# A recommender on one core: third-layer weight slabs two to a place, seven slabs held for the last rows, seven extra matmuls

## The chip, the core and the metric

The kernel runs on one core of a Trainium2 chip. The metric is device time in microseconds (us) of one execution. The engines are TensorE (PE; its weight loads are PEld), VectorE (DVE), ScalarE (ACT), GpSimd (POOL) and SyncE (SP, which only issues transfers here). DMA transfers are issued by SP, ACT and POOL.

## What is computed

For each of 512 samples, 26 fields of 8 table rows of 64 numbers are fetched and summed per field, which gives 1664 features. Three residual layers and a sigmoid follow, all in float32:

```python
pooled = emb_table[x].sum(axis=2)            # x: (512, 26, 8), table: (125000, 64)
feat = pooled.reshape(x.shape[0], -1)        # (512, 1664)
for w1, b1, w2, b2 in layers:                # hidden widths 1024, 1024, 512
    h = jax.nn.relu(feat @ w1 + b1)
    feat = jax.nn.relu(h @ w2 + b2 + feat)
return jax.nn.sigmoid(feat @ lin_w + lin_b)
```

## The kernel before

The samples go in six tiles of 128, 128, 128, 64, 32 and 32 (`TILES`, line 27). Layers are numbered n = 0, 1, 2, and each has two products: p = 2n multiplies features by `w1`, p = 2n + 1 multiplies the hidden units by `w2`. The three `w2` stay on chip (`w2_n_sb`). `w1` does not: for every tile it is loaded again in 13 slabs of 128 rows, 512 KB each for n = 0 and 1 and 256 KB for n = 2.

**Rows.** POOL issues 820 gathers (line 481), one after the other, tile by tile, 128 table rows each, into `rows`, a ring of columns. A chunk is 128 features: 16 gathers in a tile of 128 samples, 8 in the tile of 64, and 4 in the tiles of 32, where four lookups lie side by side on the partitions. A tile has 13 chunks; the last tile's last chunk is the last four gathers. DVE adds up each chunk when it has landed (`add_rows`, line 488), in program order with its other work, which is to add the residual to the features (`add_features`, line 512). `REDUCED` (line 32) says how many chunks of the next tile DVE adds before the features of layer 0, 1, 2 and after them; for the step from one tile of 32 to the next it is `[3, 4, 3, 0]`.

**The first product.** TensorE turns each chunk (`turn_bags`, line 658), ACT copies it to the features (`copy_bags`), and TensorE multiplies it with its slab (`step`, line 741). In the last tile chunks come in units of 4, 4, 2, 1, 1, 1 (`LAST_BAG_UNITS`). In `arrive` (line 720), ahead of chunk 8 it turns chunk 10, ahead of chunk 10 it turns chunk 11, and ahead of chunk 12 chunk 12 itself; each turn waits until DVE has added that chunk. The multiplication by `lin_w` of the tile before (`multiply_last`) and its last turns lie among these steps. All of this is one program order on TensorE.

**Slabs.** SP issues all 234 slab loads in the order of their use (`USES`, lines 436 to 459). `lay_out_homes` (line 246) gives each one a place: 7 or 8 `slots` of 1024 columns, parts of the ring `rows` once it is no longer needed (`EARLY_AREAS`, `LATE_AREAS`), and a `SPARE` part of `by_batch` from the tile before the last on. The last tile's slabs of n = 2 lie in `w2[0]`, which is free after its last use. A place goes round: ahead of a load SP waits until the slab that lay there has been multiplied (`slabs_used`, counted by TensorE). A slab of n = 2 takes a place of its own though it is half as wide. In the tiles of 128, SP also fetches single table rows between slabs (`fetch_rows`).

**After the last chunk** there is only the last tile left: the product p = 1, then p = 2 to 5, each with copies, turns and bias or residual between, `lin_w`, the sigmoid, and the store.

## Time and profile before

| | |
|---|---|
| three executions | median 1072.74 us (1072.57 to 1074.39) |
| profiled execution, its own time | 1074.11 us |
| its span (first to last instruction) | 1072.2 us, so 1.9 us lie around it |
| mean granted TensorE clock | 0.821 of 2.4 GHz |
| busy: POOL, TensorE | 774.0 us, 571.0 us |
| POOL's gathers | 3.45 to 1027.0 us |
| from the last gather's end to the end of the span | 45.2 us |

Times in the rows are us from the start of the span. A row in order of time gives start, busy time, engine, line, operation, what is written and read, and the count; in brackets stands how long the engine sat idle before, and what released it. Each float32 matmul shows as two records. The granted clock is 1.00 at 2.4 GHz and 0.50 at 1.2 GHz.

### The profile page before, as it was taken

The page shows a single profiled execution, that of the slowest core. Times are in us where ns is not written, and L with a number is a line of the kernel's source. Part 1 is how long each engine was busy: PE and PEld are TensorE (multiplying, and loading weights), DVE is VectorE, ACT ScalarE, POOL GpSimd, SP SyncE. Part 2 cuts the span into 40 slices and gives each one's busy share as a digit, 9 for nine tenths or more (in the row PEclk, how much of TensorE's full clock was granted, in tenths as well). Part 3 has the DMA queues.
Part 4 walks back from the last instruction along what each step waited for, and adds up shares of the span by engine and source line. Part 5 has one row for each costly group of instructions (what it writes and reads, how often), then busy time and mean ns, then how long its engine had stood idle before and what let it go on. Part 6 is the DMA issues. An engine that isn't in the chain of part 4 may idle for free.

```text
span 1072.2 us, 14565 instructions
## 1 busy us (share of the span) xinstructions
PE 571.0 (53%) x3845; PEld 322.5 (30%) x3845; DVE 128.8 (12%) x156; ACT 136.9 (13%) x420; POOL 774.0 (72%) x824
## 2 busy tenths in 40 slices
PE   0000304005999912102799960300599998998688
PEld 0000101002546501001345630100254654457455
DVE  0100101001012111010020220100101120111111
ACT  0000000000212300000121220000021232232312
POOL 6777777777777777777777777777777777777720
PEclk9999956556999965655899995655699999999979
DMA  9942311132262531311443613131236257779893
GB/s 360 392 120 28 105 29 27 27 105 75 76 213 74 176 106 29 106 28 31 121 142 98 222 28 106 27 107 27 72 99 203 59 201 255 249 272 344 306 348 130
DMA packets 66312, 148.13 MB, mean 138 GB/s; under 512 B 20327, under 2 KB 20470, under 8 KB 66230
## 3 DMA queue, kind: packets, MB, share of 16 engines
q1 hardware_dynamic: 36220, 103.09, 26.7%
q0 software_dynamic: 26240, 26.92, 12.4%
q10 hardware_dynamic: 3770, 17.19, 4.2%
q8 instruction: 31, 0.51, 0.2%
q14 instruction: 51, 0.42, 0.1%
HBM read 147.13 MB, written 0.00 MB: 137 GB/s over the span
## 4 chain that ended last, share of the span: by engine, by line
POOL 68%; issue 23%; PE 7%; DMA 1%; ACT 0%; DVE 0%; POOLq 0%; ACTq 0%
POOL rows L481 67%; PE acc L746 6%; POOL slot L481 1%; DMA rows<-table,idx_all 1%; PE turned L687 1%; PE acc L706 0%; DMA idx_all<-idx 0%; ACT by_batch L560 0%; DVE bags L507 0%; ACT hidden L568 0%; POOLq L327 0%; PE lin_ps L792 0%; PE turned L673 0%; DVE feat L515 0%; PE turned L695 0%
## 5 line engine op out<-in xcount | busy, mean ns | idle before, releaser
L481 POOL DMA_INDIRECT rows<-table,idx_all x808 | 762.5, 944 | 249.1 <-issue 244.9
L746 PE MATMUL acc<-slot,feat 128*32 128x128 f32 (+4 forms) x1404 | 251.2, 404 | 37.0 <-ACT feat L552 33.0
L746 PE MATMUL acc<-w_sb,hidden 128*128 128x416 f32 (+3 forms) x1280 | 241.0, 439 | 8.6 <-ACT hidden L573 5.2
L675 PE MATMUL turned<-consts,bags 128*128 128x128 f32 x39 | 10.5, 406 | 436.8 <-DVE bags L507 419.1
L746 PEld LDWEIGHTS acc<-slot,feat 128*32 128x32 f32 (+2 forms) x1404 | 132.2, 154 | 132.1 <-issue 81.2
L507 DVE TENSOR_REDUCE bags<-rows 128x128 f32<-128x1024 f32 (+2 forms) x75 | 90.8, 1228 | 536.4 <-DMA rows<-table,idx_all 536.4
L746 PEld LDWEIGHTS acc<-w_sb,hidden 128*32 128x32 f32 (+2 forms) x1280 | 118.9, 146 | 102.7 <-issue 79.0
L675 PEld LDWEIGHTS turned<-consts,bags 128*128 128x128 f32 x39 | 6.4, 198 | 444.7 <-DVE bags L507 329.5
L515 DVE TENSOR_TENSOR feat<-turned,feat 128x384 f32<-128x384 f32 (+4 forms) x72 | 31.8, 446 | 359.2 <-PE turned L687 326.0
L552 ACT ACTIVATE feat<-turned 128x512 f32<-128x512 f32 (+4 forms) x23 | 9.1, 398 | 453.3 <-PE turned L675 426.2
L560 ACT ACTIVATE by_batch<-acc 128x416 f32<-128x416 f32 (+4 forms) x88 | 39.5, 448 | 182.0 <-PE acc L746 180.1
L589 ACT ACTIVATE feat<-feat,params 128x128 f32<-128x128 f32 x117 | 38.8, 391 | 71.4 <-DVE feat L515 69.6
L687 PE MATMUL turned<-consts,by_batch 128*128 128x128 f32 x224 | 41.7, 286 | 11.5 <-ACT by_batch L560 11.0
L687 PEld LDWEIGHTS turned<-consts,by_batch 128*128 128x128 f32 x224 | 28.2, 143 | 46.5 <-issue 26.0
L573 ACT ACTIVATE hidden<-turned,params 128x128 f32<-128x128 f32 x60 | 17.4, 367 | 30.9 <-PE turned L687 30.9
L597 ACT ACTIVATE feat<-feat,params 128x64 f32<-128x64 f32 (+1 forms) x78 | 18.2, 323 | 0.0
L552 ACT ACT_TABLE_LOAD x1 | 1.3, 1283 | 117.8 <-issue 117.8
L481 POOL DMA_INDIRECT slot<-table,idx_all x12 | 11.3, 942 | 3.7 <-issue 3.7
L746 PE MATMUL acc<-rows,feat 128*32 128x128 f32 (+2 forms) x240 | 13.1, 306 | 0.8 <-ACT feat L583 0.6
L792 PE MATMUL lin_ps<-feat,params 128*1 128x128 f32 (+2 forms) x156 | 13.1, 242 | 0.0
L583 ACT ACTIVATE feat<-feat 128x384 f32<-128x384 f32 (+2 forms) x18 | 7.5, 416 | 30.1 <-DVE feat L515 30.1
L792 PEld LDWEIGHTS lin_ps<-feat,params 128*1 128x1 f32 x156 | 10.3, 87 | 2.2
(25 smaller groups left out, 79.6 us busy)
## 6 DMA issues: line engine op xcount, KB each, us to landing
slot<-w SPq DMA_DIRECT2D x138, 512.0 KB
slot<-table SPq DMA_DIRECT2D x960, 0.2 KB
slot<-w SPq DMA_DIRECT2D x58, 256.0 KB
w_sb<-w ACTq DMA_DIRECT2D x2, 6656.0 KB, 38.7
rows<-table,idx_all POOLq DMA_INDIRECT x808, 2.5
slot<-table ACTq DMA_DIRECT2D x576, 0.2 KB
rows<-w SPq DMA_DIRECT2D x14, 512.0 KB, 8.4
w_sb<-w ACTq DMA_DIRECT2D x1, 3328.0 KB, 60.2
```

The source lines that it names most:

```text
L481: nc.gpsimd.indirect_dma_start(place, None, table_d, bass.IndirectOffsetOnAxis(ap=idx_all[:, chunk.index + g:chunk.index + g + 1], axis=0) ...
L507: nc.vector.tensor_reduce(bags[:, k, :].rearrange("p (f d) -> p f d", f=FPC), gathered.rearrange("p (f l d) -> p f d l", f=FPC, d=DIM), AX ...
L515: nc.vector.tensor_tensor(features, turned_ap, residual, ALU.add).then_inc(unit_added, 1)
L552: nc.scalar.activation(feat_of(tile)[:, begin:begin + count], bag_bank(tile, u)[:, 0:count * tile.m].rearrange("p (k b) -> p k b", k=count ...
L560: nc.scalar.activation(by_batch[:, b.first:b.first + b.width], sum_of(tile, p, s)[:, 0:b.width], ACT.Copy).then_inc(bank_copied, 1)
L573: last = nc.scalar.activation(hidden[:, b.base + i, :], turned[u % 2][:, i * P:(i + 1) * P], ACT.Relu, bias=params[:, at:at + 1])
L589: last = nc.scalar.activation(feat[:, k], feat[:, k], ACT.Relu, bias=params[:, B2[n] + k:B2[n] + k + 1])
L597: last = nc.scalar.activation(residual[:, k], feat[:, k], ACT.Identity, bias=params[:, B2[n] + k:B2[n] + k + 1])
L675: last = nc.tensor.transpose(out, bag, ident)
L687: last = nc.tensor.transpose(turned[u % 2][:, i * P:(i + 1) * P], by_batch[:, at:at + P], ident)
L746: last = nc.tensor.matmul(sum_of(tile, p, s)[j * m:(j + 1) * m, 0:blocks[s].width], source[:, k], weights[:, column:column + blocks[s].width],
L792: last = nc.tensor.matmul(lin_ps[0:1, 0:m], params[:, LIN_W + k:LIN_W + k + 1], feat_of(tile)[:, k], start=at == 0, stop=at == FC - 1)
```

## The change

1. `lay_out_homes`: slabs of n = 2 lie two to a place, except the last tile's. The first takes a place, the second goes into the other half (columns 512 on) of the place that the first took, and the place is free again after both. A slab has a home of place and half, with a semaphore for each, and `used_before` leaves out the sibling in the same place.
2. `AHEAD = 6`: ahead of the seventh slab of the last tile's n = 1, SP waits until the last chunk of rows has landed. Seven slabs of n = 1 lie behind that, and then those of n = 2.
3. `BUSY`: in the last tile's first product, TensorE executes matmuls whose result is not used (128x128 identity by 512 columns of `w2[1]`, into `acc[0]`): 1 ahead of chunk 10, 3 ahead of chunk 11, 3 ahead of chunk 12, each before that chunk's `arrive`.
4. `REDUCED` for (32, 32) goes from `[3, 4, 3, 0]` to `[3, 4, 2, 0]`: the last tile's chunk 9 is added after the features of layer 2 of the tile before, no longer ahead of them.

```diff
--- before.py
+++ after.py
@@ -30,7 +30,7 @@
 
 
 REDUCED = {(128, 128): [0, 2, 2, 1], (128, 64): [0, 4, 4, 1], (64, 64): [0, 3, 2, 0], (64, 32): [0, 6, 4, 1],
-           (32, 32): [3, 4, 3, 0]}
+           (32, 32): [3, 4, 2, 0]}
 REDUCED_IN = [REDUCED[pair] for pair in zip(TILES, TILES[1:])] + [[0] * 4]
 REDUCED_BEFORE = [0] + [sum(r) for r in REDUCED_IN[:-1]]
 
@@ -38,6 +38,9 @@
 BAG_UNITS, LAST_BAG_UNITS = [4, 4, 4, 1], [4, 4, 2, 1, 1, 1]
 
 EARLY_UNITS = 2
+
+
+BUSY = {10: 1, 11: 3, 12: 3}
 
 
 
@@ -54,6 +57,9 @@
 DIRECT = [4, 4, 4, 0, 0, 0]
 DIRECT_TILES = [t for t, count in enumerate(DIRECT) if count]
 BY_SYNC = 80
+
+
+AHEAD = 6
 
 
 
@@ -246,7 +252,7 @@
 def lay_out_homes():
 
 
-    free, homes = list(range(BESIDE)), []
+    free, homes, half_free = list(range(BESIDE)), [], []
     for i, (t, n, k) in enumerate(USES):
         if i == USE[DIRECT_TILES[-1], 1, ALL[DIRECT_TILES[-1]].f_order()[0][0]]:
             free = free + [BESIDE]
@@ -257,10 +263,15 @@
         if i == USE[LAST, 1, ALL[LAST].f_order()[0][0]]:
             free = free + LATE_AREAS
         if t == LAST and n == 2:
-            homes.append(IN_W2 + ALL[t].f_order().index(next(o for o in ALL[t].f_order() if o[0] == k)))
+            homes.append((IN_W2 + ALL[t].f_order().index(next(o for o in ALL[t].f_order() if o[0] == k)), 0))
+        elif n == 2 and half_free:
+            homes.append((half_free.pop(), 1))
+            free.append(homes[-1][0])
         else:
-            homes.append(free.pop(0))
-            free.append(homes[-1])
+            free += half_free
+            half_free = []
+            homes.append((free.pop(0), 0))
+            (half_free if n == 2 else free).append(homes[-1][0])
     return homes
 
 
@@ -274,7 +285,10 @@
 
 def used_before(i):
 
-    return max([at + 1 for at in range(i) if HOMES[at] == HOMES[i]], default=0)
+
+    slot, half = HOMES[i]
+    earlier = [at for at in range(i) if HOMES[at][0] == slot]
+    return max([at + 1 for at in earlier[:len(earlier) - half]], default=0)
 
 
 def sync_places(t):
@@ -364,14 +378,17 @@
             begin = RESIDUAL_AT[tile.t]
             return feat_all[:, :, begin:begin + tile.m]
 
-        def slab_at(slot, width):
+        def slab_at(home, width):
+            slot, half = home
+            begin = half * HIDDENS[-1]
             if slot < SLOTS:
-                return slots[slot][:, 0:width]
+                return slots[slot][:, begin:begin + width]
             if slot in AREAS:
-                area = slot - SLOTS
-                return rows[:, area * AREA * DIM:area * AREA * DIM + width]
+                begin += (slot - SLOTS) * AREA * DIM
+                return rows[:, begin:begin + width]
             if slot == SPARE:
-                return by_batch[:, QUADS * QUAD - max(HIDDENS):QUADS * QUAD - max(HIDDENS) + width]
+                begin += QUADS * QUAD - max(HIDDENS)
+                return by_batch[:, begin:begin + width]
             at = slot - IN_W2
             return w2[0][:, at // 3, at % 3 * 512:at % 3 * 512 + width]
 
@@ -387,7 +404,7 @@
         idx_in = sem("idx_in")
         small_in = sem("small_in")
         w2_in = [sem(f"w2_{n}_in") for n in range(3)]
-        slab_in = {slot: sem(f"slab_in{slot}") for slot in sorted(set(HOMES))}
+        slab_in = {home: sem(f"slab_in{home[0]}_{home[1]}") for home in sorted(set(HOMES))}
         slabs_used = sem("slabs_used")
         rows_in = [sem(f"rows_in{i}") for i in range(LANDINGS)]
         by_sync_in = {t: sem(f"by_sync_in{t}") for t in DIRECT_TILES}
@@ -434,9 +451,12 @@
 
             sp.wait_ge(idx_in, 16)
             for i, (t, n, k) in enumerate(USES):
-                slot, before = HOMES[i], used_before(i)
+                (slot, _), before = HOMES[i], used_before(i)
                 for fetch in SYNC_FETCHES.get((t, n, i - USE[t, n, ALL[t].order_of(2 * n)[0][0]]), []):
                     fetch_rows(*fetch)
+                if (t, n) == (LAST, 1) and i == USE[t, n, ALL[t].f_order()[0][0]] + AHEAD:
+
+                    sp.wait_ge(rows_in[(len(CHUNKS) - 1) % LANDINGS], landed(len(CHUNKS) - 1))
                 if before:
 
                     sp.wait_ge(slabs_used, before)
@@ -456,7 +476,7 @@
                 elif slot >= IN_W2:
 
                     sp.wait_ge(bank_done, banks_before(LAST, 2))
-                sp.dma_start(slab_at(slot, HIDDENS[n]), w1_d[n][k * P:(k + 1) * P, :]).then_inc(slab_in[slot], 16)
+                sp.dma_start(slab_at(HOMES[i], HIDDENS[n]), w1_d[n][k * P:(k + 1) * P, :]).then_inc(slab_in[HOMES[i]], 16)
 
             sp.wait_ge(y_ready, len(TILES))
             sp.dma_start(out_d[:, FIRST_ROW[LAST]:BATCH], y[:, 0:TILES[LAST]]).then_inc(stored, 16)
@@ -758,6 +778,9 @@
                         turn_bags(tile, 0)
                     turn_rest(ALL[t - 1], 2 * LAYERS - 1)
                 for i, (at, s) in enumerate(steps):
+                    if tile.last and p == 0 and s == 0:
+                        for _ in range(BUSY.get(at, 0)):
+                            nc.tensor.matmul(acc[0][:, :], ident, w2[1][:, 0, 0:512], start=True, stop=True)
                     if tile.late and p == 0 and s == 0 and at == tile.bag_units[0]:
                         multiply_last(ALL[t - 1])
                     if i == head:
```

## Rows read from the trace of the kernel before

**Rows 1.** The page: chain that ended last by engine, and GpSimd's group of row gathers

```profile
POOL 68%; issue 23%; PE 7%; DMA 1%; ACT 0%; DVE 0%; POOLq 0%; ACTq 0%
...
L481 POOL DMA_INDIRECT rows<-table,idx_all x808 | 762.5, 944 | 249.1 <-issue 244.9
```

**Rows 2.** Chain of waits, 1000 to 1034 us: start, us, what

```profile
1021.09 0.95 POOL rows L481
...
1026.08 5.75 DMA rows<-table,idx_all
...
1031.85 0.43 DVE bags L507
```

**Rows 3.** DMA view, 934 to 942 us: rows gathers by GpSimd, count, median us to landing

```profile
rows<-table,idx_all POOLq DMA_INDIRECT x7, 2.5
```

**Rows 4.** The same view, 1012 to 1017 us

```profile
rows<-table,idx_all POOLq DMA_INDIRECT x5, 6.0
```

**Rows 5.** Stretches: us, busy us of each engine, granted clock, DMA share, GB/s

```profile
990.00:999.00 9.00, 8.68 (x202) 6.29 (x195) 1.27 (x4) 4.37 (x19) 6.87 (x8) 1.00 0.99 346
999.00:1004.00 5.00, 4.36 (x109) 2.93 (x104) 1.04 (x3) 1.30 (x4) 3.78 (x5) 1.00 0.22 51
...
1012.50:1018.60 6.10, 0.00 (x1) 0.00 (x0) 0.75 (x2) 0.61 (x2) 4.58 (x6) 0.84 1.03 389
...
1029.70:1033.75 4.05, 1.05 (x18) 0.67 (x18) 0.43 (x2) 0.43 (x2) 0.00 (x0) 1.00 1.02 408
1033.75:1040.60 6.85, 6.38 (x66) 3.20 (x70) 0.58 (x1) 0.77 (x4) 0.00 (x0) 0.50 1.02 411
```

**Rows 6.** SyncE's queue in order of time, 985 to 1050 us: start, us, issues

```profile
993.47 2.08 SPq L459 DMA_DIRECT2D slot<-w  x4
1002.53 0.88 SPq L459 DMA_DIRECT2D rows<-w  x2
...
1021.43 2.76 SPq L459 DMA_DIRECT2D slot<-w  x4
...
1036.15 0.91 SPq L459 DMA_DIRECT2D rows<-w  x2
```

**Rows 7.** VectorE in order of time, 1004 to 1040 us; brackets: idle before, and releaser

```profile
1011.73 0.42 DVE L507 TENSOR_REDUCE bags<-rows 128x128 f32<-128x256 f32 x1 [6.65 <-DMA rows<-table,idx_all]
1017.16 0.42 DVE L507 TENSOR_REDUCE bags<-rows 128x128 f32<-128x256 f32 x1 [5.01 <-DMA rows<-table,idx_all]
...
1025.25 0.43 DVE L507 TENSOR_REDUCE bags<-rows 128x128 f32<-128x256 f32 x1 [3.24 <-DMA rows<-table,idx_all]
```

**Rows 8.** TensorE in order of time, 1008 to 1072 us

```profile
1018.61 0.48 PE L687 MATMUL turned<-consts,by_batch 128*128 128x128 f32 x1 [6.11 <-ACT by_batch L560]
...
1028.26 0.41 PE L673 MATMUL turned<-consts,bags 128*128 128x32 f32 x2
...
1032.33 0.41 PE L673 MATMUL turned<-consts,bags 128*128 128x32 f32 x2 [2.65 <-DVE bags L507]
...
1034.69 1.93 PE L746 MATMUL acc<-w_sb,hidden 128*32 128x256 f32 x16 [0.37 <-ACT hidden L568]
...
1044.16 0.42 PE L706 MATMUL acc<-biases,consts 12*32 12x128 f32 x8
...
1052.06 0.65 PE L746 MATMUL acc<-rows,feat 128*32 128x128 f32 x16
1052.52 1.05 PE L746 MATMUL acc<-w_sb,hidden 128*32 128x256 f32 x16
...
1059.54 0.42 PE L706 MATMUL acc<-biases,consts 12*32 12x128 f32 x8
```

**Rows 9.** TensorE, 560 to 600 us: first product of a 128-row tile

```profile
559.77 10.46 PE L746 MATMUL acc<-slot,feat 128*128 128x512 f32 x24
```

**Rows 10.** Waits of the whole run: TensorE on slab transfers

```profile
PE acc L746 <- DMA slot<-w: 0.8, 2, 0.5
```

**Rows 11.** Slab loads of line 459: issue to landing

```profile
DMA to landing us min/median/max: 2.7/6.6/8.8
```

## The prediction

> **What bounds the kernel now.** I read the page's chain first, then the chain of waits over the last 70 us, then each engine in order of time over the same stretch, and last the granted clock and the DMA rate by stretch. The chain is GpSimd for 68% and "issue" for 23%, which is the 0.3 us between two gathers: 820 gathers at 0.94 + 0.30 us follow each other without a gap from 3.4 to 1027.0 us, and no other engine holds them up [rows 1]. The change touches no gather, so that time stands. What is left is the tail. The last gather is issued at 1026.08 and its rows are usable 5.75 us later; VectorE adds them, and at 1032.33 TensorE, idle for 2.65 us, turns the last chunk [rows 2, 8]. I call this moment T. From T to the end of the span (1072.2) are 39.9 us, nearly all a serial path through TensorE. So the change is worth what it does to T, and to the 39.9 us behind it.
>
> Two things in the tail look recoverable. Rows that land beside slab transfers take longer: 2.5 us from issue while no slab is under way [rows 3], 6.0 us at a DMA share near 1 [rows 4]. And TensorE works little while it waits for the last rows (1.05 us busy of 4.05), after which its clock is granted at 0.50, the 1.2 GHz level, for 6.85 us [rows 5]. In that stretch lies the first product with w2.
>
> **Clock behind T.** That product goes from 1034.69 to the bias at 1044.16, 9.47 us; the same product of the next layer, at 2.4 GHz, goes from 1052.52 to 1059.54, 7.02 us [rows 8]. If the idle matmuls keep the clock up, the tail is 2.45 us shorter.
>
> **Slabs two to a place.** The number of loads stays 234, and TensorE waited for slabs 0.8 us in the whole run [rows 10], so earlier slabs are worth at most 0.8 us by themselves, and that mostly before POOL's end, where it is hidden: nothing. If the cover went, a late slab would show as a wait of that size. What the pairs do change is when SP's queue is full. Before, SP stops between 995.6 and 1002.5, for places of the fifth tile's layer 2 slabs [rows 6], and the DMA engines stand at a share of 0.22 from 999 to 1004 [rows 5]. With pairs the gates of these loads are uses of the product before, the last of which released the loads at 993.47 and just after [rows 6], so SP runs on through the fifth tile's layer 2 slabs into the last tile's layer 0. In the spare place SP now stops one load earlier (fifth tile's tenth slab, until 961); that slab is multiplied ten us later, so nothing follows. SP's single-row fetches of the first tiles stand behind gates that come no later than before: nothing.
>
> **REDUCED.** At 1011.73 VectorE adds a chunk, then waits 5.01 us for chunk 9 at 1017.16, and only then adds the fifth tile's last features [rows 7]; ACT stands behind that, and TensorE 6.11 us, until 1018.61 [rows 8]. Without that wait the features follow at about 1012 to 1013, and TensorE enters the last tile near 1014.3. That is some 4 us off TensorE's start but not off T, since it then waits for chunk 9, 10 and 11 in turn. What is late next is rows. But the places of the last tile's first four steps come free at 1015 and not from 1021.43 [rows 6], so this gap of SP closes too.
>
> **The wait of SP (AHEAD).** Six slabs of n = 1 go out ahead of it. From the first layer 2 slab of the fifth tile, at about 990, to the last of these six are 13 of 256 KB and 19 of 512 KB, 3.4 + 10.0 MB. The engines move 346 GB/s with small slabs and 389 with large ones [rows 5], of which gathers take 26 (128 x 256 bytes each 1.25 us): 3.4/0.320 + 10.0/0.363 = 38 us. So the transfers released before the wait run without a pause to about 1028. **The rows of chunks 10 and 11 then land beside slabs**, as at 1012 to 1017, and only the very last gather profits. Before, chunk 11 had luck: its last gather went out at 1021.09, just as SP paused, and VectorE began on it at 1025.25, 4.16 us later [rows 2, 7]. I take the nearest contended row, 6.0 us, for it; the other end is 2.5. Behind the wait stand seven slabs, 3.67 MB, at 411 GB/s 8.9 us [rows 5], the first after 2.7 at best [rows 11]; released at 1031 they are in by 1042. Before, the last went out at 1036.15 [rows 6], and its step was at 1052.06 [rows 8], 19.7 us after T. That is 9 us of cover, and the last tile's n = 2 loads wait for w2[0] in any case, until the product with w2 is done. Nothing for these; without cover, a late slab costs what it is late.
>
> **The idle matmuls.** 128 x 512 takes 10.46 us for 24 records, two to a matmul, so 0.87 us each [rows 9]; seven are 6.1 us in TensorE's program order. The one ahead of chunk 10 is hidden behind the wait for chunk 11. The other six are not, and this decides the sum: they all lie between the turn of chunk 11 and the turn of chunk 12. That path is turn 0.41 (at 1028.26) [rows 8], step 0.46 (1052.06 to 1052.52), 3 x 0.87, step 0.46, 3 x 0.87: 6.55 us. The four gathers between the two chunks take only 5.0 us of POOL. So T is set by chunk 11 plus 6.55, unless chunk 12 is over 1.5 us later than its distance.
>
> **Sum.** Chunk 11: 1021.09 + 6.0, plus 0.5 for VectorE (1031.83 to 1032.33) [rows 2, 8], is 1027.6. T = 1027.6 + 6.55 = 1034.1, against 1032.33: 1.8 us later. The tail is 2.45 us shorter. The profiled execution would go from 1074.11 (span 1072.2 and 1.9 around it) to 1073.5. It lies 1.37 us above the median and near the top of the runs; whether the other runs lost less to the clock, the trace can't say, so I take half of the 1.37 off: **1072.8 us**, no change that can be measured. A measurement of this kernel tells 0.2%, 2.1 us, from no change. Bounds: landing of chunk 11 from 2.5 to 6.0 (3.5 us down); clock under the idle matmuls at 1.00 or at 0.50 (below).
>
> **Rivals.**
>
> *A. Chunk 11 lands free of slabs* (faster). If SP's transfers run out by 1023 rather than 1028, the gathers of chunk 11 land in 2.5 to 4.16 us. T is 1030.6 to 1032.3, which with the clock is 2.5 to 4.1 us gained, so 1070.8 to 1069.3, in the middle **1070.1**. For it: landing fell to 2.5 whenever SP paused [rows 3]. Against: 13.4 MB at the rows' rates. The Trainium skill, "DMA: Bandwidth & Descriptors", section "Issuing engines are not separate DMA queues", says that transfers of all issuing engines run on the same 16 DMA engines and interleave; by that rule rows gain as soon as slabs are held back, and the trace agrees (2.5 against 6.0 us). Chance 0.27.
>
> *B. The clock falls under the idle matmuls* (slower). With the earlier start TensorE is idle some 2 us before chunk 10 and 3 us before chunk 11, with one idle matmul and two steps between. If that is too little, as 1.05 of 4.05 us was [rows 5], the clock is 0.50 when the six matmuls begin. A stretch as long as the one before (6.85 us) holds 3.4 us less work; that part of it falls into the idle time, so I price it at 2.9: T = 1037.0, **1075.7 us**. It decides from 2.1 us lost on. A stretch half as long costs up to 1.7 and stays with my forecast. For it: the idle time, and that the matmuls ahead of chunk 11 come only after its wait. Against: these matmuls fill the whole array, and one lies in the gap. Chance 0.20.
>
> *C. The idle matmuls do not hold the clock behind T,* so the 2.45 us don't come, or the other runs had them already: 1.8 us later at most, **1074.5**, within 0.2%. The slow stretch follows idle time each time I see it, so 0.05.
>
> **How the numbers follow.** Forecast 0.48, A 0.27, B 0.20, C 0.05. Faster 0.27, same 0.53 (forecast and C), slower 0.20. The range takes in A down to quiet landing, 1069.3, and most of B: 1069.3 to 1075.4.
>
> **What would show it.** Right: DMA share near 1 from 999 to about 1028; chunk 11's add near 1027; VectorE's last add done before TensorE comes to the last turn, so that the wait of 2.65 us ahead of it is gone and six wide matmuls end at T; T near 1034; first w2 product about 7.0 us; seven slabs issued near 1031 and no wait for them. A: chunk 11's add before 1025, T near 1031. B: granted clock 0.50 between 1027 and 1034. Wrong altogether: a wait of TensorE on slabs behind T, or gathers that don't follow at 1.25 us.

## The result, and the profile after

The changed kernel takes 1074.84 us (median of 12 runs, 1073.02 to 1078.03), the kernel before, run beside it, 1073.29 us (12 runs, 1071.54 to 1075.54). The ratio is **1.0021, interval [1.0012, 1.0029]**: slower by about 2.2 us. The forecast was 1072.8 us, no change that can be measured. The time lies in the forecast's range, but it is a slowdown clear of noise. The prediction gave a slowdown a chance of 0.20, and named another mechanism for it than the one that came.

The profiled execution of the changed kernel took 1076.44 us, its span is 1074.5 us. The page's chain by engine and the group of gathers, to be read against [rows 1]:

```profile
POOL 64%; issue 21%; PE 13%; DMA 1%; ACT 1%; DVE 1%; DVEq 0%; ACTq 0%
...
L501 POOL DMA_INDIRECT rows<-table,idx_all x808 | 764.4, 946 | 249.2 <-issue 245.6
```

The gathers are the same 808, but 1.9 us longer in the sum, and the chain now holds TensorE for 13% instead of 7%. It no longer runs through the last rows. It leaves the gathers with the one issued at 998.09, whose chunk VectorE adds ahead of the fifth tile's features of layer 1, and goes on through TensorE to the end. The chain of waits, 995 to 1024 us, against [rows 2]:

```profile
998.09 6.40 DMA rows<-table,idx_all
...
1004.86 0.42 DVE feat L535
...
1005.77 1.08 PE acc L766 x16
...
1021.87 0.33 PE turned L707
```

TensorE in order of time, to be read against [rows 8]:

```profile
1021.87 0.33 PE L707 MATMUL turned<-consts,by_batch 128*128 128x128 f32 x1 [0.82 <-ACT by_batch L580]
...
1029.31 1.13 PE L783 MATMUL acc<-w_sb,consts 128*128 128x512 f32 x2
1030.27 0.30 PE L693 MATMUL turned<-consts,bags 128*128 128x32 f32 x2
1030.51 0.65 PE L766 MATMUL acc<-slot,feat 128*32 128x128 f32 x16
1031.08 2.84 PE L783 MATMUL acc<-w_sb,consts 128*128 128x512 f32 x6
1033.85 0.64 PE L766 MATMUL acc<-rows,feat 128*32 128x128 f32 x16
1034.43 2.84 PE L783 MATMUL acc<-w_sb,consts 128*128 128x512 f32 x6
1037.11 0.30 PE L693 MATMUL turned<-consts,bags 128*128 128x32 f32 x2
...
1039.21 1.07 PE L766 MATMUL acc<-w_sb,hidden 128*32 128x256 f32 x16 [0.37 <-ACT hidden L588]
...
1045.91 0.42 PE L726 MATMUL acc<-biases,consts 12*32 12x128 f32 x8
...
1052.84 0.86 PE L766 MATMUL acc<-rows,feat 128*32 128x128 f32 x22 [0.71 <-issue]
```

L783 are the idle matmuls. The turn of chunk 12, the moment T, is at 1037.11 without a wait ahead of it; the 2.65 us of [rows 8] are gone, and two blocks of three idle matmuls stand in their place. The first product with w2 takes 1039.21 to 1045.91, 6.70 us, instead of 9.47. VectorE's add ahead of the fifth tile's features of layer 1, and its last two adds, against [rows 7]:

```profile
1004.52 0.42 DVE L527 TENSOR_REDUCE bags<-rows 128x128 f32<-128x256 f32 x1 [5.15 <-DMA rows<-table,idx_all]
...
1027.04 0.43 DVE L527 TENSOR_REDUCE bags<-rows 128x128 f32<-128x256 f32 x1 [3.72 <-DMA rows<-table,idx_all]
1033.85 0.43 DVE L527 TENSOR_REDUCE bags<-rows 128x128 f32<-128x256 f32 x1 [6.38 <-DMA rows<-table,idx_all]
```

The first of these in the kernel before:

```profile
1000.78 0.42 DVE L507 TENSOR_REDUCE bags<-rows 128x128 f32<-128x256 f32 x1 [3.11 <-DMA rows<-table,idx_all]
```

Chunk 11 is added by 1027.5, and TensorE comes to it at 1030.27, 2.8 us later: in this execution TensorE's late start, and not the rows, sets that turn. Chunk 12 is added by 1034.3, and TensorE comes to it 2.8 us later as well. The last gather was issued at 1028.12 here, at 1026.08 before [rows 2], so its rows were usable after 5.73 us, as before (5.77). Stretches, with the granted clock and the DMA share third and second from the end, against [rows 5]:

```profile
999.00:1004.00 5.00, 3.73 (x78) 2.07 (x66) 0.37 (x1) 1.39 (x6) 3.78 (x5) 1.00 1.06 378
...
1018.60:1024.00 5.40, 4.34 (x103) 2.74 (x99) 1.50 (x5) 1.42 (x5) 4.18 (x5) 0.98 0.46 155
1024.00:1029.00 5.00, 5.00 (x156) 4.63 (x152) 0.43 (x1) 0.70 (x3) 3.78 (x5) 1.00 0.81 296
1029.00:1034.00 5.00, 5.00 (x49) 2.37 (x40) 0.15 (x1) 0.20 (x1) 0.06 (x1) 1.00 1.02 393
1034.00:1041.00 7.00, 6.17 (x74) 3.24 (x72) 0.87 (x2) 1.20 (x5) 0.00 (x0) 1.00 1.01 380
```

The clock stays at 1.00, the 2.4 GHz level, through T and behind it. The transfers close the gap of the kernel before, as forecast (1.06 from 999 to 1004, against 0.22). But they do not run without a pause to 1028: there is a gap (0.46) from 1018.6 to 1024.

### The profile page after: what moved, and what is told of

It is laid out like the page before. It is cut to its first block, busy times and chain, and to the rows that moved or that the text cites. A ratio compares the mean times of both kernels' runs of the same rounds, so it can differ in the third digit from the quotient of the medians.

```text
span 1074.5 us, 14594 instructions
## 1 busy us (share of the span) xinstructions
PE 577.4 (54%) x3859; PEld 324.6 (30%) x3859; DVE 128.4 (12%) x156; ACT 137.2 (13%) x420; POOL 776.0 (72%) x824
## 4 chain that ended last, share of the span: by engine, by line
POOL 64%; issue 21%; PE 13%; DMA 1%; ACT 1%; DVE 1%; DVEq 0%; ACTq 0%
POOL rows L501 63%; PE acc L766 11%; POOL slot L501 1%; PE turned L707 1%; PE acc L783 1%; DMA rows<-table,idx_all 1%; DVE bags L527 0%; DMA slot<-table,idx_all 0%; DMA idx_all<-idx 0%; ACT hidden L593 0%; ACT by_batch L580 0%; PE early_bags L693 0%; PE lin_ps L815 0%; PE acc L726 0%; PE turned L715 0%
## 5 line engine op out<-in xcount | busy, mean ns | idle before, releaser
L580 ACT ACTIVATE by_batch<-acc 128x416 f32<-128x416 f32 (+4 forms) x88 | 39.5, 449 | 183.6 <-PE acc L766 183.6
L766 PE MATMUL acc<-rows,feat 128*32 128x128 f32 (+1 forms) x256 | 12.4, 289 | 1.0 <-issue 0.7
```

What stands on the lines that cost most here:

```text
L580: nc.scalar.activation(by_batch[:, b.first:b.first + b.width], sum_of(tile, p, s)[:, 0:b.width], ACT.Copy).then_inc(bank_copied, 1)
L766: last = nc.tensor.matmul(sum_of(tile, p, s)[j * m:(j + 1) * m, 0:blocks[s].width], source[:, k], weights[:, column:column + blocks[s].width],
```

## The experiments

Except for the first two, each kernel was timed in five rounds beside the kernel before on the same chip; the ratios are to that kernel. Edits are against the changed kernel ("change") or the kernel before. Two quantities are worked out from each profile: T - L, from the issue of the last gather (L) to the turn of the last chunk (T), and end - T, from there to the end of the span. A table at the end has them for all.

### One part at a time

**Both kernels again** (no edit, one profiled execution each on one chip).

> The kernel before, once more, for GpSimd's pace on the chip that the next three share. Between the two profiles on hand, GpSimd's gathers follow each other in 1.2486 us (before) and 1.2512 us (after), from the first gather on. Theory 1 (the pace belongs to the chip or the execution, the change acts in the tail): here the pace is whatever this chip has, the same for all four kernels within 0.0005 us, and the time from the last gather's issue to TensorE's last chunk turn is again 6.2 us, with the fifth tile's layer-1 features at about 25 us before the last gather. Theory 2 (the changed kernel slows the gathers): 1.2486 us here and 1.251 us in every kernel with the pairs.

> The changed kernel on the same chip. Theory 1: pace as in the kernel before on this chip; last chunk turned 8 to 9.5 us after the last gather's issue (6.2 before), the end of the span 37.3 us after that turn (39.9 before); so the part of the span behind the last gather is 0 to 0.7 us longer. Theory 2: the pace is 0.002 us a gather slower, 2 us in 820.

Measured: 1073.38 and 1073.84 us. The second profile of the change enters the last tile sooner than the first, yet T - L is 8.48 us against 8.99: a late T does not need the late start of the first profile. Neither theory's pace came: it is 1.2486 us a gather in the kernel before and 1.2494 in the change here, 1.2495 and 1.2494 in the two kernels that follow. The second profile of before has the clock at 1.00 behind T with no idle matmul in the program, and is no shorter for it. Its TensorE:

```profile
1034.23 1.07 PE L746 MATMUL acc<-w_sb,hidden 128*32 128x256 f32 x16 [0.37 <-ACT hidden L568]
...
1040.93 0.42 PE L706 MATMUL acc<-biases,consts 12*32 12x128 f32 x8
...
1049.48 0.43 PE L746 MATMUL acc<-slot,feat 128*32 128x128 f32 x8 [1.96 <-issue]
...
1050.56 1.81 PE L746 MATMUL acc<-w_sb,hidden 128*32 128x256 f32 x16
...
1052.70 5.09 PE L746 MATMUL acc<-w_sb,hidden 128*32 128x160 f32 x96
```

The first w2 product takes 6.70 us. But then TensorE sits idle for 1.96 us without any semaphore, at 1047.5, and the clock falls: the next product begins with 1.81 us for 16 records that take 1.05 at 2.4 GHz [rows 8]. End - T is 39.5 us, as in the first profile (39.9), where the first product took 9.47.

**Pairs alone, and all but the pairs** (changed lines only).

```diff
 # pairs_only
-BUSY = {10: 1, 11: 3, 12: 3}
+BUSY = {}
-           (32, 32): [3, 4, 2, 0]}
+           (32, 32): [3, 4, 3, 0]}
-                if (t, n) == (LAST, 1) and i == USE[t, n, ALL[t].f_order()[0][0]] + AHEAD:
-                    sp.wait_ge(rows_in[(len(CHUNKS) - 1) % LANDINGS], landed(len(CHUNKS) - 1))
 # no_pairs
-        elif n == 2 and half_free:
+        elif False:
-            (half_free if n == 2 else free).append(homes[-1][0])
+            free.append(homes[-1][0])
```

> The pairs alone; no wait of SP, no idle matmuls, [3, 4, 3, 0] as before. Theory 1: fifth tile's layer-1 features about 3 us later than before as in the changed kernel, clock 0.50 behind it, TensorE enters the last tile at 1019 to 1022; no idle matmuls, so the last chunk is turned when its rows are there, 5.7 to 6.3 us after the last gather's issue; the clock falls at the end as before: 0.999 to 1.001 of the kernel before. Theory 2: 1.002.

> The changed kernel without the pairs: slabs of layer 2 one to a place as before; the wait of SP, the seven idle matmuls and the [3, 4, 2, 0] stay. Theory 1 (pairs keep the DMA engines full at 999 to 1005 us, so the chunk that VectorE adds ahead of the fifth tile's layer-1 features lands 2.5 us later, TensorE idles, its clock falls to 0.50 for the fifth tile's layer 2, and it enters the last tile at 1021.9 and not 1014): without them TensorE enters the last tile near 1014, the clock is 1.00 through 1005 to 1012, chunk 11 turns when its rows are there and the last chunk is turned 6 to 8 us after the last gather's issue; 1 to 2.5 us faster than the changed kernel, so 0.998 to 1.000 of the kernel before. Theory 2: the pace goes back to that of the kernel before and 2 us are won without any change in the tail.

Measured: 0.9998 [0.9989, 1.0007] and 1.0016 [1.0007, 1.0026]. The pairs are worth nothing, as forecast, and the slowdown stays without them, against theory 1 of no_pairs (0.998 to 1.000): TensorE entered the last tile at 1017.92 and not near 1014.

**REDUCED alone, and all but it** (edits of the same kind: `[3, 4, 2, 0]` with the three other parts undone; `[3, 4, 3, 0]` in the change).

> [3, 4, 2, 0] alone on the kernel before. Theory 1: TensorE enters the last tile 4 us earlier, near 1014, waits for chunks 9, 10 and 11, and T is set by the rows, 5.3 to 6.3 us after the last gather; behind T either the clock falls (end 39.5 us behind T) or TensorE comes to the last layer-1 slabs before they are there: 0.999 to 1.0005. Theory 2: no difference either.

> The changed kernel with [3, 4, 3, 0] as before: VectorE adds chunk 9 ahead of the fifth tile's last features again. Theory 1: TensorE enters the last tile 6 to 7 us before the last gather, comes late to chunk 11 (turned 2.5 to 4 us after the last gather's issue) and 6.9 us later to the last chunk: T 9.4 to 10.9, 1.002 to 1.003. If its coming late does not matter: 1.002 as the changed kernel.

Measured: 1.0001 [0.9992, 1.0010] and 1.0017 [1.0008, 1.0027]. Worth nothing either way. In no_reduced T is 9.89 us after L, as theory 1 had it, but the kernel is no slower than the change.

**SP's wait alone, and all but it** (only the two lines of the wait added to the kernel before; only these removed from the change).

> SP's wait for the last rows alone on the kernel before. Six layer-1 slabs go ahead, seven wait. Theory 1: the last rows land up to 2 us sooner if the six slabs are through by then, T 4 to 6 us after the last gather; the seven slabs are in 12 us after the rows, ahead of their steps if the clock falls behind T as before, and up to 1 us late if it does not: 0.998 to 1.0005. Rival (holding the slabs back makes them late): a wait of TensorE over 2 us before the second product of layer 1, 1.001 or more.

> The changed kernel without SP's wait for the last rows. Theory 1: T is set by the idle matmuls, 8.5 to 9 us after the last gather's issue, whether the last rows land 5.5 or 6 us after it; slabs are earlier than needed: 1.0013 to 1.0025, as the changed kernel. Rival (the wait makes slabs late and costs): 1.001 or less.

Measured: 1.0004 [0.9995, 1.0013] and 1.0012 [1.0004, 1.0021]. The wait does not bring the last rows in sooner: the last add comes 5.9 us after L with it alone, 5.8 in the kernel before.

**Idle matmuls alone, and all but them** (`BUSY` added to the kernel before; `BUSY = {}` in the change).

> The seven idle matmuls alone on the kernel before. Theory 1: chunk 11 is turned 2 to 4 us after the last gather's issue and the last chunk 6.9 us after that, so T is 8.5 to 10.5 us after the last gather's issue; the clock stays at 1.00 and no slab is late, the end is 37 us behind T: 45.5 to 47.5 us behind the last gather, 1.001 to 1.002 of the kernel before. Theory 2: the pace is as in the kernel before unless these matmuls themselves slow it.

> The changed kernel without its seven idle matmuls. Theory 1 (the six matmuls between the turns of chunk 11 and chunk 12 set the moment T of the last turn, 8.5 to 9.0 us after the last gather's issue against 6.0 to 6.3 before, and what they win behind T, 2.5 us, is no more than what they cost): without them T is set by the rows, 5 to 6 us after the last gather's issue; TensorE idles ahead of it and the clock falls once more, so the end is 38 to 39.5 us behind T and not 37; in sum 0.5 to 2 us faster than the changed kernel, 0.999 to 1.0005 of the kernel before. Theory 2 (GpSimd's pace, slower by 0.0008 to 0.0025 us a gather in the three kernels with the change's late parts, is what costs 2 us): T moves as said but the time stays at 1.0015 or more, with 1.249 us a gather or above.

Measured: 1.0024 [1.0015, 1.0034] and 1.0004 [0.9995, 1.0013]. The slowdown comes with the idle matmuls and goes with them; the other three parts add nothing to it. T - L of busy_only, 10.85 us, and its ratio lie a little above what was expected. The theory that the change slows the gathers does not explain the difference: the pace is 1.2491 us a gather in the slower of the two and 1.2487 in the other, 0.3 us over all gathers, and over the profiles of all kernels it varies from 1.2486 to 1.2511.

### How many, and where

The line of the change, and what stands in its place in each kernel:

```diff
 # doubled              BUSY = {10: 1, 11: 6, 12: 6}
 # last_three           BUSY = {10: 1, 12: 3}
 # early_only           BUSY = {10: 3}
 # fitted               BUSY = {10: 3, 12: 2}
 # fitted_ahead3        BUSY = {10: 3, 12: 2}, AHEAD = 3
-BUSY = {10: 1, 11: 3, 12: 3}
```

> The changed kernel with five idle matmuls in place of seven, put where TensorE idles without them: 3 ahead of chunk 10 (2.6 us, into the 3.2 us wait for chunk 11), none ahead of chunk 11, 2 ahead of chunk 12 (1.7 us, into the 2.2 us wait for the last chunk). Theory 1 (the seven cost T because six of them lie behind the turn of chunk 11, and the rest of the change is neutral): T goes back to 5.8 to 6.3 us after the last gather's issue, the clock stays at 1.00 behind it, no slab is late, the end is 36.8 to 37.5 us behind T: 0.9975 to 0.9995 of the kernel before, 2 to 4 us faster than the changed kernel. Rival (what costs is the matmuls' presence, by a slower pace of the gathers, not their place): 1.001 or more.

> As the one before, and SP lets three layer-1 slabs go ahead of its wait, not six. In the changed kernel the last rows landed no sooner than before (last add 5.7 to 6.1 us after the last gather's issue), since the six slabs were still under way. Theory 1: with three, the DMA engines run out near the last gathers, the last add is 2.5 to 4.5 us after the last gather's issue and T 3.2 to 5; the ten slabs that wait need 13 us and come at most 1.5 us late to the second product of layer 1: 0.996 to 0.999. Rival (the held slabs become the bound): a wait of TensorE over 2 us for slabs behind T, 0.999 or more.

> The change, with 1, 6 and 6 idle matmuls ahead of chunks 10, 11 and 12 instead of 1, 3 and 3. Theory (the idle matmuls behind the turn of chunk 11 lie on the path to T at their full length, and the clock they hold up is worth about 1.1 us): the path from the turn of chunk 11 to the turn of chunk 12 grows from 6.9 us by six more at 0.92 to 0.95, to 12.5; T about 14 us after the issue of the last gather; nothing more is won from the clock, which is up already. 5.6 us more than the changed kernel: ratio to the kernel before about 1.0073, 1079.8 to 1080.8 us at a kernel before of 1072.7. Rival (the slowdown comes from something else that idle matmuls bring, such as later gathers or a later start, and their length is mostly hidden): under 1.0045.

> The change, with 1 and 3 idle matmuls ahead of chunks 10 and 12, none ahead of chunk 11. Theory: the path between the two turns is 0.4 + 2 x 0.5 + 3 x 0.93 = 4.2 us, and the chunk is four gathers, 5.0 us, behind: the three fit into the wait, T stays at about 6.0 to 6.4 us after the issue of the last gather. The slowdown of 2.2 us is gone: ratio 0.9990 to 1.0005, the lower end if the clock behind T is held at 1.00 (first w2 product about 6.8 us), the upper if it isn't (8 to 9.5 us). Rival (idle matmuls cost wherever they stand): 3 of 6 left, so 1.0010 to 1.0015.

> The change, with 3 idle matmuls ahead of chunk 10 and none after it, so nothing but narrow steps for about 5 us ahead of T. It tells the clock term from the rest. Theory: T as without any idle matmuls, about 6 us after the issue of the last gather, and if the clock is at 0.50 behind T as in the change without idle matmuls, the ratio is that kernel's, 1.0004 (1.0000 to 1.0008); if the three are enough to hold it at 1.00, 0.9993 as with 3 and 2 ahead of chunks 10 and 12. I expect the former, with the first w2 product at 8.5 to 9.5 us instead of 6.7.

Measured: fitted 0.9993 [0.9985, 1.0002], fitted_ahead3 0.9991 [0.9980, 1.0001], doubled 1.0062 [1.0046, 1.0078], last_three 0.9999 [0.9988, 1.0009], early_only 1.0001 [0.9992, 1.0010]. The ratio of fitted_ahead3 is not the 0.996 to 0.999 of its theory; fitted's is the slow end of its own.

Doubled shows the price of T. From the turn of chunk 11 to T its TensorE has no idle time:

```profile
1029.29 0.30 PE L693 MATMUL turned<-consts,bags 128*128 128x32 f32 x2
1029.53 0.65 PE L766 MATMUL acc<-slot,feat 128*32 128x128 f32 x16
1030.10 5.42 PE L783 MATMUL acc<-w_sb,consts 128*128 128x512 f32 x12
1035.45 0.65 PE L766 MATMUL acc<-rows,feat 128*32 128x128 f32 x16
1036.02 5.42 PE L783 MATMUL acc<-w_sb,consts 128*128 128x512 f32 x12
1041.28 0.30 PE L693 MATMUL turned<-consts,bags 128*128 128x32 f32 x2
```

That is 11.99 us against 6.84 in the change, 0.86 us for each of the six more, and the end moves with it: 4.4 us more by the ratios. Where the idle matmuls fit into the wait for rows (fitted, last_three, early_only), T - L is 6.3 to 6.4 us, close to the 6.0 to 6.25 of the kernel before, and the slowdown is gone. In fitted TensorE still waits for the rows behind both groups of idle matmuls (L783):

```profile
1024.09 2.84 PE L783 MATMUL acc<-w_sb,consts 128*128 128x512 f32 x6
1027.85 0.41 PE L693 MATMUL turned<-consts,bags 128*128 128x32 f32 x2 [0.92 <-DVE bags L527]
...
1029.20 1.98 PE L783 MATMUL acc<-w_sb,consts 128*128 128x512 f32 x4
1032.43 0.41 PE L693 MATMUL turned<-consts,bags 128*128 128x32 f32 x2 [1.25 <-DVE bags L527]
```

If only their number counted, five of the seven would give 1.0015, outside fitted's interval. A kernel with all seven inside waits was not run. So much as expected. What was not: last_three holds the clock at 1.00 through T and the first product, and wins nothing by it. Its stretches, and the row that ends the third:

```profile
1036.40:1043.20 6.80, 6.72 (x135) 4.22 (x135) 0.42 (x1) 0.93 (x5) 0.00 (x0) 1.00 1.03 392
1043.20:1049.40 6.20, 6.20 (x205) 5.16 (x201) 0.48 (x2) 1.08 (x4) 0.00 (x0) 1.00 0.96 311
1049.40:1051.60 2.20, 0.02 (x3) 0.00 (x0) 0.00 (x0) 0.28 (x1) 0.00 (x0) 1.00 1.01 363
1051.60:1055.50 3.90, 3.86 (x50) 2.21 (x50) 0.59 (x1) 0.56 (x2) 0.00 (x0) 0.56 0.86 324
```

```profile
1051.64 1.07 PE L766 MATMUL acc<-rows,feat 128*32 128x128 f32 x16 [2.22 <-issue]
```

It is the idle time of the second profile of the kernel before again, 2.22 us, and the clock at 0.56 after it. In fitted_ahead3 the rows do land sooner (last add 3.4 us after L, T - L 4.75), but TensorE then waits 0.94 us for a slab in the n = 1 product.

### What TensorE waits for in the n = 1 product

All but one of the first 17 profiles (the kernel before, the change and the 15 runs above) have idle time "<-issue" in this product, 0.36 to 2.22 us. It stands at a fixed place of TensorE's program and not at a slab: after 184 of the product's 208 matmul records in the six profiles without idle matmuls, and two records, which is one matmul, earlier for each idle matmul ahead of it (after 178 with three, 176 with four, 174 with five, 170 with seven, 158 with thirteen). So TensorE waits for instructions there. In each of the 16 the idle time ends 2.25 to 2.74 us after the start of a transfer of queue 8, which the DMA view calls instruction (31 transfers, 0.51 MB in the whole run of the kernel before, so some 16 KB each). That queue 8 is TensorE's is read from its pace: those transfers start 3.7 to 161 us apart, and in 24 of the 30 stretches between them TensorE has 210 to 295 matmul and weight-load records. The next three runs take away what stands in that transfer's way: SP holds the thirteen loads of n = 2, which otherwise follow the end of the first w2 product, until the eleventh slab of n = 1 is used.

```diff
+                if (t, n) == (LAST, 2) and i == USE[t, n, ALL[t].f_order()[0][0]]:
+                    sp.wait_ge(slabs_used, USE[LAST, 1, ALL[LAST].f_order()[0][0]] + 11)
                 if before:
```

held_only is the kernel before with these lines, the other two are fitted and fitted_ahead3 with them.

> The kernel before, with one wait more: SP issues the thirteen 256 KB loads of the last tile's n = 2 only when the eleventh slab of n = 1 has been multiplied, some 6 us later than before, where they follow the end of the first w2 product at once. It tests where the clock's gain goes: in all but one of the profiles so far TensorE sits idle in the last tile's n = 1 product without a semaphore, the idle time ends 2.25 to 2.76 us after the start of a 16 KB transfer of the instruction queue, and the earlier TensorE comes, the longer it waits (0.4 us in the change, 2.0 to 2.2 us where T is early and the clock 1.00). Theory: the slab loads delay that transfer; without them it starts about 4.5 us after the one ahead of it (as in the change without SP's wait) rather than 5.8 to 6.2, the idle time is at most 0.3 us, and 0.5 to 1.5 us are won: ratio 0.9986 to 0.9996. Rival (the idle time has another cause, or TensorE's own pace sets when the transfer is asked for): the idle time stays 0.8 to 2 us, ratio 0.9996 to 1.0006. If the held loads come too late, TensorE waits for slabs behind 1061 us, which its waits would show.

> The change with 3 and 2 idle matmuls ahead of chunks 10 and 12, and with the thirteen loads of n = 2 held until the eleventh slab of n = 1 has been multiplied. Theory (idle matmuls that fit into the wait keep the clock up, and what that wins is partly given back to the instruction transfer, which the slab loads delay): the idle time of 1.04 us that this kernel showed without the hold is gone or below 0.3, ratio 0.9980 to 0.9988 against 0.9993 without the hold. Rival (the hold does nothing): 0.9990 to 0.9996, with the idle time at 1 us.

> As fitted_held, with SP's wait for the last rows ahead of the fourth slab of n = 1 instead of the seventh. Without the hold this kernel had the last rows in 1.6 to 2 us sooner, but TensorE waited 0.94 us for a slab and 0.45 us without a semaphore, ratio 0.9991. Theory: with the thirteen loads out of the way the ten slabs behind the wait land sooner and the instruction transfer too: both waits together under 0.5 us, ratio 0.9970 to 0.9982, the fastest of all kernels here. Rival (the ten slabs are late because they are released late, whatever follows them): the slab wait of about 0.9 us stays, ratio 0.9985 to 0.9993.

Measured: 1.0028 [1.0017, 1.0039], 1.0015 [1.0004, 1.0027] and 1.0014 [1.0003, 1.0025]. The idle time is gone in all three, as the theory wanted, and the times are worse, against all of its ratios. The transfer starts 3.55, 3.59 and 4.28 us after the one ahead of it instead of 5.76 (kernel before), 5.46 and 5.96; from T to the first slab of n = 2 the two fitted kernels take 23.3 to 23.4 us instead of 25.4 to 25.9. But the held loads then come too late. held_only's TensorE and its stretches there:

```profile
1060.93 0.42 PE L749 MATMUL acc<-w_sb,feat 128*32 128x128 f32 x8 [1.02 <-DMA w_sb<-w]
...
1063.05 3.29 PE L749 MATMUL acc<-w_sb,feat 128*32 128x128 f32 x40 [0.28 <-DMA w_sb<-w]
...
1067.57 5.24 PE L749 MATMUL acc<-w_sb,hidden 128*32 128x256 f32 x56 [0.37 <-ACT hidden L571]
```

```profile
1043.80:1051.10 7.30, 7.30 (x238) 6.10 (x236) 0.48 (x2) 1.62 (x6) 0.00 (x0) 1.00 0.07 26
...
1063.00:1067.50 4.50, 3.66 (x41) 1.24 (x41) 0.66 (x2) 0.77 (x3) 0.00 (x0) 0.51 0.08 26
```

The n = 1 product runs through with the DMA engines nearly empty (0.07). In the n = 2 product TensorE waits for four slabs, 1.8 us in all, and then has its clock at 0.51: 56 records take 5.24 us, against 2.75 for the same records in the profile after. The miss of the ratios is this price, which the expectation of held_only named and none sized. (The profiled execution of held_only, 1079.58 us, is the slowest of its seven; in the median the price is smaller.) The cause of the idle time is shown, by one profile of each of the three kernels: the slab loads that run beside the instruction transfer. A version that has both, an earlier place for the n = 2 slabs or a shorter hold, was not tried.

### All profiles side by side

us; "w2 first" and "w2 second" are the products p = 1 and p = 3 up to the next bias, n = 1 the product between them, "idle" its time "<-issue"; "to n = 2" goes from T to the first slab of n = 2. From there to the end all kernels without a hold take 12.2 to 12.3.

| kernel | BUSY ahead of 10/11/12 | T - L | w2 first | n = 1 | idle | w2 second | to n = 2 | end - T |
|---|---|---|---|---|---|---|---|---|
| before | - | 6.25 | 9.47 | 8.36 | 0.81 | 7.02 | 27.6 | 39.9 |
| before, second profile | - | 6.00 | 6.70 | 9.63 | 1.96 | 8.25 | 27.2 | 39.5 |
| pairs_only | - | 5.78 | 6.69 | 9.66 | 1.68 | 8.19 | 27.2 | 39.4 |
| reduced_only | - | 5.93 | 8.60 | 8.43 | 0.89 | 6.75 | 27.0 | 39.3 |
| ahead_only | - | 6.37 | 8.28 | 9.17 | 1.64 | 7.03 | 27.1 | 39.3 |
| no_busy | - | 5.91 | 8.99 | 8.30 | 0.76 | 6.75 | 27.3 | 39.5 |
| early_only | 3/0/0 | 6.39 | 8.25 | 8.82 | 1.08 | 6.68 | 27.0 | 39.2 |
| last_three | 1/0/3 | 6.27 | 6.69 | 10.73 | 2.22 | 7.27 | 27.3 | 39.5 |
| fitted | 3/0/2 | 6.32 | 6.70 | 8.77 | 1.04 | 7.33 | 25.4 | 37.7 |
| fitted_ahead3 | 3/0/2 | 4.75 | 6.69 | 9.64 | 0.45 | 7.07 | 25.9 | 38.2 |
| after | 1/3/3 | 8.99 | 6.70 | 8.46 | 0.71 | 7.50 | 25.2 | 37.4 |
| after, second profile | 1/3/3 | 8.48 | 6.70 | 8.12 | 0.36 | 7.22 | 24.6 | 36.8 |
| no_pairs | 1/3/3 | 8.53 | 6.70 | 8.61 | 0.87 | 6.95 | 24.8 | 37.0 |
| no_reduced | 1/3/3 | 9.89 | 6.70 | 8.11 | 0.36 | 6.95 | 24.3 | 36.5 |
| no_ahead | 1/3/3 | 8.12 | 6.69 | 7.64 | 0 | 6.95 | 23.8 | 36.0 |
| busy_only | 1/3/3 | 10.85 | 6.70 | 9.08 | 1.33 | 6.94 | 25.3 | 37.5 |
| doubled | 1/6/6 | 13.86 | 6.70 | 8.68 | 0.97 | 7.34 | 25.3 | 37.5 |
| held_only | - | 6.61 | 8.49 | 7.36 | 0 | 6.67 | 25.8 | 45.2 |
| fitted_held | 3/0/2 | 5.85 | 6.70 | 7.36 | 0 | 6.68 | 23.4 | 41.2 |
| fitted_ahead3_held | 3/0/2 | 5.51 | 6.70 | 7.40 | 0 | 6.67 | 23.3 | 39.7 |

## Why the prediction was wrong

**The bound: right.** GpSimd's gathers set L, nothing in the change touches them, and T and the path behind it decide.

**Pairs, REDUCED, SP's wait, each at nothing: right** (0.9998, 1.0001, 1.0004), though not every reason was. TensorE entered the last tile at 1021.87 in the first profile after, not near 1014.3: VectorE no longer waits for chunk 9 ahead of the features of layer 2, but it waited to 1004.52, not to 1000.78 as in the kernel before, for the chunk ahead of the features of layer 1. The prediction saw the pairs fill the DMA engines from 999 to 1004 and did not count what the rows that land there then lose. In that execution this moved the turn of chunk 11, and with it T; in the second profile of the change it did not. The seven slabs behind SP's wait were not late in the change. Whether their transfers reach into the n = 1 product is open: no_ahead, without the wait, is the only one of the six profiles with 1/3/3 that has no idle time there, but busy_only has no such wait either, and 1.33 us.

**T: the mechanism right, the term too small. This is the step that failed.** T is set by the turn of chunk 11 plus the path through six idle matmuls, as worked out. Over the six profiles with 1/3/3, T - L is 9.14 us in the mean, over the six with no idle matmuls 6.04: T comes **3.1 us later, not 1.8** (2.5 over the four that have the change's `REDUCED`; no_reduced and busy_only, which have not, have the largest T - L). The path was 6.83 to 6.94 us in all six, against 6.55: 0.3 to 0.4 of it. Chunk 11 was turned 1.2 to 4.0 us after L, 2.26 in the mean, against the 1.5 (1027.6) of the sum: 0.7 more. The sum let TensorE wait there for the rows. In three of the six it did, and turned the chunk 1.44 us after L in the mean, so the landing was priced well. In the other three (the change's first profile, no_reduced, busy_only) TensorE came 2.8 to 3.5 us after the chunk had been added, 3.07 us after L; that TensorE is in time is the assumption that failed. And the kernel before is usually 0.2 better than in the profiled execution (6.25).

**Clock behind T: the size right, the reason only in part.** The sum took 2.45 us off, read from one product. End - T is 36.88 us in the mean with 1/3/3 and 39.48 without: 2.6 us. But the table says why it can't be read from that product: with no idle matmuls it takes anything from 6.7 to 9.5 us, and the way to n = 2 is 27.0 to 27.6 in every case. Of these kernels, those that are quick in the first w2 product mostly wait longer for instructions in the n = 1 product, and two of the six (1.96 and 1.68 us) lose the clock there. last_three is the clean case: clock at 1.00, T on time, nothing won. In the change the idle time is shorter since T is later while the transfers are not; some of the 2.6 us are thus the 3.1 coming back, which is argued from the table, while the cause of the wait is shown by the three holds. One row speaks against it: fitted has T on time and the clock at 1.00, and still only 1.04 us of idle time and 37.7 us behind T. What the 2.6 us consist of stays open.

**Half of the 1.37 us taken off: not for the reason given.** It was to allow for runs that lose less to the clock. But the six profiles without idle matmuls have 39.3 to 39.9 us behind T, whatever their clock, and 39.48 in the mean against 39.86 in the one used: some 0.4 of the 1.37 was a longer tail. The rest lies where the change does nothing and would have come off whole, which makes the forecast 1072.1 to 1072.5. So this step brought the forecast nearer to the measured time by luck.

**What adds up.** By the profiles 3.1 - 2.6 = 0.5 us slower, and L is 0.7 us later in the mean with 1/3/3 (1026.62 against 1025.93): 1.2 us. By the timed runs the five kernels with 1/3/3 stand at 1.0018 in the mean and the four without at 1.0002, 1.7 us apart. The profiled executions scatter by 1 to 2 us round their kernel's median, so this is as near as six of them can tell. The four with the change's `REDUCED` show no loss behind L at all: 45.35 us from there to the end, against 45.52 without idle matmuls; and of the 2.3 us between the first two profiles 2.0 are the later last gather. So the timed runs show that the idle matmuls are the cause, since the slowdown comes with them, goes without them and grows with their number; how it divides between T, the tail and the gathers is not shown. Of the 2.0 us between the forecast and the measured median, 0.55 is the level of that series (the kernel before at 1073.29, not 1072.74). Whether the later gathers belong to the change stays open: single profiles with 1/3/3 have L at 1025.55 and at 1028.12, and the pace differs from the first gather on, long before the first idle matmul. In early_only, last_three and doubled it is 1.2509 to 1.2510 us, with three, four and thirteen of them.

**Rivals.** A (chunk 11 lands free of slabs) came by its condition and not by its gain: SP's pause was there, at 1018.6 to 1024, and chunk 11's add began 3.9 us after its last gather (1023.12), within A's 2.5 to 4.16, but that gather was itself 2 us later, and TensorE came to the chunk 2.8 us after its add. B (the clock falls under the idle matmuls) gave the right side for a wrong reason: the clock is at 1.00 from 1024 to 1041. C (no clock gain) gave 1074.5, the nearest number, by luck: the clock was held, and the tail is 2.6 us shorter. Of its other half, that other runs had the clock already, this much came: two of the six profiles without idle matmuls have it at 1.00 behind T, with no shorter tail. The rule of the Trainium skill that the prediction weighed ("DMA: Bandwidth & Descriptors", section "Issuing engines are not separate DMA queues") was used for the rows alone, which won nothing by the wait ahead of the seventh slab (last add 5.9 us after L against 5.8, though 3.4 with the wait ahead of the fourth). That slab loads also delay TensorE's instruction transfers, which the holds show, was not foreseen.

## What to carry to other kernels

Work that only keeps an engine's clock up is free while it ends inside a wait; every matmul of it that stands behind the last wait but one is on the path at its full length (here 0.86 us each). Ahead of pricing a slow stretch as a loss, look whether the next stretch is short in the same execution: if their sum is the same in several profiles, something later sets the time, and the gain of the first is lost in front of it. Time that an engine spends on "issue" deserves a look at the instruction queue's transfers and at what runs beside them.

## What was not expected of the hardware

Instruction transfers of TensorE can end on the critical path when the DMA engines are full. The one in question started 4.8 to 6.6 us after the one ahead of it in the 16 profiles with idle time, 4.6 in the 17th, 3.6 to 4.3 with the loads of n = 2 out of the way, and TensorE stood still for up to 2.2 us. The Trainium skill, "Runtime: NRT & Kernel Launch", section "Instruction fetch mechanics", says that instructions come in blocks of 16 KiB by a DMA queue of the sequencer's own and that the cost of crossing a block is "mostly hidden"; here it was hidden without those loads and, in 16 profiles of 17, not with them. The transfer in last_three, ahead of the 2.22 us, in the DMA view of 1049.3 to 1049.4 us (queue, count, MB, share):

```profile
q1 hardware_dynamic: 18, 0.03, 81.0%
q8 instruction: 1, 0.02, 60.2%
```

Idle times of 1.68 to 2.22 us in a TensorE that was otherwise busy were followed by a granted clock of 0.57 to 0.65 over the next 4 us (pairs_only, second profile of the kernel before, last_three). One of 0.71 us in the change, one of 1.04 in fitted and one of 1.64 in ahead_only were not.
